# A feature matrix laid out slot by slot: 27 dot-product operands 128 bytes apart instead of side by side

## The chip, the cores and the metric

The kernel runs on one core of one Trainium2 chip. The metric is device time in microseconds (us), lower is better. TensorE has two levels of granted clock, 1.2 and 2.4 GHz, and a profile gives the granted clock as a share of the upper one.

## What is computed

A recommendation model's upper part, for 2048 samples, each with 27 feature vectors of 128 numbers: a dense one and one row from each of 26 tables, picked by an index.

```python
combined = jnp.concatenate([dense_output[:, None, :], embeddings], axis=1)      # 2048 x 27 x 128
interactions = jnp.einsum('bfd,bgd->bfg', combined, combined)                   # 27 x 27 per sample
z = jnp.concatenate([dense_output, interactions[:, iu, ju]], axis=1)            # upper triangle, 351 pairs
h = jnp.concatenate([z, dense_output], axis=1)
h = jnp.maximum(h @ W_top1 + b_top1, 0.0)                                       # 607 -> 512
h = jnp.maximum(h @ W_top2 + b_top2, 0.0)                                       # 512 -> 256
y = h @ W_top3                                                                  # 256 -> 1
```

## The kernel before

The samples are worked through in 16 tiles of 128, and in 8 pairs of tiles of 256. All is float32. The order on every engine is written out by hand, and semaphores tie the engines together.

- **Fetched rows.** Of the 26 tables, 17 are gathered row by row: GpSimd (POOL) issues one indirect DMA for each table and tile (`fetch`, line 276), in five groups of 4, 4, 4, 4 and 1, into `rows`, which has two buffers. The buffer of tile t may be written again once TensorE has turned the same group of tile t-2. Four more tables are gathered in this way in the first two tiles alone. That makes 16 x 17 + 2 x 4 = 280 gathers.
- **Turned rows.** TensorE turns each 128x128 block of rows (`turn_rows`, line 305) into `turn_ps`, so that the 128 numbers of a vector lie in the partitions, and ScalarE (ACT) copies a group into `feat` (`place_rows`, line 634).
- **Picked rows.** The other nine tables are small. DVE makes one-hot matrices (line 507), TensorE multiplies them with the tables, split in two parts (`pick`, line 344), and ScalarE copies the result into `staged` (line 627), slot by slot for 256 samples. `place_staged` (line 645) copies it from there to `feat`, with 6 or with 4 slots at a time.
- **Dot products.** `feat` holds, for each of two tiles, 128 samples x 27 slots, with the slots innermost. `gram_blocks` (line 319) multiplies each sample's 128x27 block by itself: 32 matmuls to a block of 32 samples, four blocks to a tile. Four samples in a row go to the four groups of 32 output partitions (`gram_ps[s * SUB:s * SUB + F, ...]`). A float32 matmul shows as two weight loads (LDWEIGHTS) and two MATMULs in the trace, so a block has 64 of each, and the whole run 16 x 4 x 64 = 4096.
- **Behind that.** ScalarE takes `gram_ps` to `gram` (`keep_gram`, line 654), DVE transposes it in 32x32 blocks (lines 534 and 535) and copies the diagonals into `pairs` (line 540). TensorE turns those (line 330), and DVE copies them to `zt` (line 545). Layers one and two (lines 355, 357 and 372) are TensorE's, the score DVE's.

In the main loop (pairs 2 to 7, tiles 2 to 13) TensorE's row for one tile mixes four gram blocks, five groups of turns, four or five picks, and the layers of an earlier pair. The last pair's order ends with four gram blocks of tile 15, the last turns of pairs, and both layers.

Of the kernel before, what the change touches and what calls it, by code (L numbers as in the profile page):

```python
# [5 lines left out]
F32 = mybir.dt.float32  # L6
# [4 lines left out]
ACT = mybir.ActivationFunctionType  # L11

P = 128
# [6 lines left out]
F = len(SLOTS)  # L20
# [4 lines left out]
SUB = 32  # L25
QUADS = P // SUB
# [18 lines left out]
BANKS = 2  # L45
# [4 lines left out]
def turn_no(t, g):  # L50

    return t * NG + g + min(t + 1, 2)


def pick_no(i, o):
    return o if i == 0 else N0 + (i - 1) * NS + o


def staged_no(t):

    return max(1, 2 * t)
# [18 lines left out]
def tower(nc, dense_t, ids_fetched, ids_selected, tables, padded, w1_pairs, w1_dense, w2, w3, b1, b2, out):  # L80
# [10 lines left out]
    with ExitStack() as ctx:  # L91
        def sb(name, shape, dt):
            return ctx.enter_context(nc.sbuf_tensor(name, shape, dt))

        def psum(name, shape):
            return ctx.enter_context(nc.psum_tensor(name, shape, F32))
# [20 lines left out]
        ids_b = sb("ids_b", [P, NS, N], I32)  # L117
        onehot = sb("onehot", [P, RING, CHUNKS, N], F32R)
        staged = sb("staged", [P, S0, N], F32)
        feat = sb("feat", [P, 2, P, F], F32)  # L120

        gram = sb("gram", [P, F, SUB], F32)
        z = sb("z", [P, F + K_MAX, SUB], F32)
# [11 lines left out]
        turn_ps = psum("turn_ps", [P, BANKS, 512])  # L135
# [157 lines left out]
        def _(pe):  # L293
# [14 lines left out]
            def gram_blocks(t, c):  # L308

                u, k = t % 2, t * GRAMS + c  # L310
                if c == 0:
                    pe.wait_ge(turn_taken, turn_no(t, NG - 1) + 1)
                    pe.wait_ge(staged_taken, staged_no(t))
                if k >= 2:
                    pe.wait_ge(gram_taken, k - 1)
                for j in range(GB):
                    for s in range(QUADS):
                        p = (c * GB + j) * QUADS + s
                        m = pe.matmul(gram_ps[s * SUB:s * SUB + F, c % 2, j * F:(j + 1) * F],  # L319
                                      feat[:, u, p, :], feat[:, u, p, :], start=True, stop=True)  # L320
                m.then_inc(grammed, 1)

            def turn_pairs(t):
# [71 lines left out]
            for c in range(GRAMS):  # L395
                gram_blocks(0, c)
                turn_rows(1, c - 1)
                pick(1, c)
# [6 lines left out]
            turn_rows(1, 4)  # L405

            gram_blocks(1, 0)
            pick(1, 8)
            for c in range(1, GRAMS):
                gram_blocks(1, c)  # L410
                turn_rows(2, c - 1)
# [6 lines left out]
            for i in range(1, NP - 1):  # L418
                t = 2 * i
# [37 lines left out]
            i, t = NP - 1, NT - 2  # L457
# [158 lines left out]
        def _(act):  # L616
# [12 lines left out]
            def place_rows(t, g):  # L629

                a, b = (S0 - NE, S0) if g < 0 else GROUPS[g]
                k = turn_no(t, g)
                act.wait_ge(turned, k + 1)
                act.activation(feat[:, t % 2, :, a:b],  # L634
                               turn_ps[:, k % BANKS, 0:(b - a) * P].rearrange("d (s p) -> d p s", p=P), ACT.Copy)\
                    .then_inc(turn_taken, 1)

            def place_staged(t, part):

                i, u = t // 2, t % 2  # L640
                a, b = (HEAD, S0) if part else (0, HEAD)
                act.wait_ge(pick_taken, pick_no(i, b - 2) + 1)
                if part == 0:
                    act.wait_ge(staged_in, 16 * (i + 1))
                act.activation(feat[:, u, :, a:b],  # L645
                               staged[:, a:b, u * P:(u + 1) * P].rearrange("d s p -> d p s"), ACT.Copy)\
                    .then_inc(staged_taken, 1)

            def keep_gram(t, c):
# [14 lines left out]
            make_high(1)  # L664
            keep_pick(0, 0)
            place_rows(0, -1)
            make_high(2)
            keep_pick(0, 1)
            place_rows(0, 0)
            place_rows(0, 1)  # L670
            make_high(3)
            keep_pick(0, 2)
# [3 lines left out]
            place_rows(0, 3)  # L676
            keep_pick(0, 4)
            place_staged(0, 0)
            place_rows(0, 4)
            make_high(5)  # L680
            place_staged(1, 0)
            for c in range(GRAMS):
                keep_gram(0, c)
# [11 lines left out]
            keep_gram(1, 0)  # L695
            keep_pick(1, 8)
            place_staged(2, 0)
            for c in range(1, GRAMS):
                keep_gram(1, c)
# [6 lines left out]
            for i in range(1, NP - 1):  # L706
                t = 2 * i
# [37 lines left out]
            i, t = NP - 1, NT - 2  # L745
# [61 lines left out]
```

## Time and profile before

| | |
|---|---|
| median of 3 runs | 386.98 us (385.04 to 387.7) |
| the profiled execution's own time | 387.44 us |
| its span, from first to last instruction | 385.6 us |
| mean granted TensorE clock | 0.946 |
| TensorE matmuls busy | 329.0 us (85%) |
| TensorE weight loads busy | 296.7 us (77%) |
| GpSimd busy | 267.6 us (69%) |
| VectorE busy | 255.8 us (66%) |
| ScalarE busy | 157.5 us (41%) |

The engines are PE (matmuls of TensorE), PEld (its weight loads, which lie beside the matmuls), DVE (VectorE), ACT (ScalarE), POOL (GpSimd) and SP (SyncE, which issues direct DMAs). Busy time is the union of an engine's instructions. Register, branch and DMA-issuing instructions are not counted as busy, and the busy share is a mean over stages with different limits. Records of matmuls are pipelined and lie over one another, so that the mean time of one is longer than its share of the busy time.

### The profile page before, as it was taken

The page shows a single profiled execution, that of the slowest core. Times are in us where ns is not written, and L with a number is a line of the kernel's source. Part 1 is how long each engine was busy: PE and PEld are TensorE (multiplying, and loading weights), DVE is VectorE, ACT ScalarE, POOL GpSimd, SP SyncE. Part 2 cuts the span into 40 slices and gives each one's busy share as a digit, 9 for nine tenths or more (in the row PEclk, how much of TensorE's full clock was granted, in tenths as well). Part 3 has the DMA queues.
Part 4 walks back from the last instruction along what each step waited for, and adds up shares of the span by engine and source line. Part 5 has one row for each costly group of instructions (what it writes and reads, how often), then busy time and mean ns, then how long its engine had stood idle before and what let it go on. Part 6 is the DMA issues. An engine that isn't in the chain of part 4 may idle for free.

```text
span 385.6 us, 13516 instructions
## 1 busy us (share of the span) xinstructions
PE 329.0 (85%) x5897; PEld 296.7 (77%) x5897; DVE 255.8 (66%) x679; ACT 157.5 (41%) x286; POOL 267.6 (69%) x287
## 2 busy tenths in 40 slices
PE   0737786679869999889996999999979999996986
PEld 0637776568759998788995998899969998984765
DVE  5998895857563988548772897669772977542142
ACT  1346541165324544416352353536342633463210
POOL 6777777777777777777777777777777777776000
PEclk9987898889998999989998999999998999998799
DMA  7959449624353243423654243425472222221000
GB/s 181 266 113 243 144 132 238 151 57 86 90 105 89 51 107 91 114 59 70 111 80 111 57 101 74 126 68 83 94 120 67 58 66 69 56 57 50 16 3 1
DMA packets 24343, 37.18 MB, mean 96 GB/s; under 512 B 6381, under 2 KB 18045, under 8 KB 24284
## 3 DMA queue, kind: packets, MB, share of 16 engines
q1 hardware_dynamic: 15324, 17.95, 21.6%
q0 software_dynamic: 8960, 18.37, 18.3%
q8 instruction: 47, 0.77, 0.8%
q14 instruction: 12, 0.10, 0.1%
HBM read 36.28 MB, written 0.01 MB: 94 GB/s over the span
## 4 chain that ended last, share of the span: by engine, by line
POOL 44%; PE 30%; issue 14%; DMA 9%; DVE 1%; POOLq 0%; ACT 0%
POOL rows L276 42%; PE pick_ps L344 10%; DMA rows<-tbl,idx 9%; PE mlp_ps L355 4%; PE gram_ps L319 4%; PE turn_ps L305 4%; PE mlp_ps L372 3%; POOL zt L276 2%; PE mlp_ps L357 1%; PE pick_ps L372 1%; PE pick_ps L355 1%; DMA idx<-ids_fetched 0%; PE pick_ps L357 0%; PE pairs_ps L330 0%; POOLq L91 0%
## 5 line engine op out<-in xcount | busy, mean ns | idle before, releaser
L276 POOL DMA_INDIRECT rows<-tbl,idx x272 | 259.1, 953 | 82.9 <-issue 80.2
L507 DVE TENSOR_SCALAR onehot<-ids_b,row_id 128x256 fp32r<-128x256 int32 x544 | 171.1, 386 | 37.7 <-PE pick_ps L344 33.8
L344 PE MATMUL pick_ps<-onehot,parts 128*128 128x256 f32 x1088 | 157.0, 300 | 15.7 <-DVE parts L524 11.0
L344 PEld LDWEIGHTS pick_ps<-onehot,parts 128*128 128x128 f32 x1088 | 144.5, 203 | 17.1 <-issue 16.0
L305 PE MATMUL turn_ps<-ident,rows 128*128 128x128 f32 x272 | 48.5, 297 | 28.5 <-DMA rows<-tbl,idx 28.0
L627 ACT ACTIVATE staged<-pick_ps 128x256 f32<-128x256 f32 x68 | 26.0, 383 | 95.7 <-PE pick_ps L344 95.2
L634 ACT ACTIVATE feat<-turn_ps 128x512 f32<-128x512 f32 (+1 forms) x82 | 51.6, 632 | 33.1 <-PE turn_ps L305 32.7
L319 PEld LDWEIGHTS gram_ps<-feat 128*27 128x27 f32 x4096 | 45.3, 106 | 19.6 <-issue 12.2
L305 PEld LDWEIGHTS turn_ps<-ident,rows 128*128 128x128 f32 x272 | 32.2, 147 | 34.3 <-DMA rows<-tbl,idx 31.2
L319 PE MATMUL gram_ps<-feat 128*27 128x27 f32 x4096 | 53.8, 195 | 4.9 <-ACT feat L634 4.6
L355 PE MATMUL mlp_ps<-zt,weights 117*128 117x256 f32 x168 | 42.3, 388 | 1.0 <-DVE zt L545 1.0
L645 ACT ACTIVATE feat<-staged 128x768 f32<-128x768 f32 (+1 forms) x30 | 40.6, 1376 | 0.2
L654 ACT ACTIVATE gram<-gram_ps 128x216 f32<-128x216 f32 x64 | 22.3, 349 | 30.3 <-PE gram_ps L319 28.5
L355 PEld LDWEIGHTS mlp_ps<-zt,weights 117*128 117x128 f32 x168 | 29.7, 190 | 4.6 <-DVE zt L545 1.2
L553 DVE TENSOR_TENSOR h<-mlp_ps,b2s 128x256 f32<-128x256 f32 x12 | 5.1, 425 | 36.6 <-PE mlp_ps L372 36.6
L661 ACT ACTIVATE h<-mlp_ps,b1s 128x256 f32<-128x256 f32 x28 | 13.3, 475 | 37.7 <-PE mlp_ps L357 37.7
L545 DVE COPY zt<-pairs_ps 117x384 f32<-117x384 f32 x16 | 13.8, 864 | 21.3 <-PE pairs_ps L330 21.3
L534 DVE STREAM_TRANSPOSE z<-gram 128x864 f32<-128x864 f32 x16 | 17.1, 1069 | 16.1 <-ACT gram L654 16.1
L372 PE MATMUL mlp_ps<-weights,h 128*128 128x256 f32 x96 | 23.6, 390 | 0.0
L372 PEld LDWEIGHTS mlp_ps<-weights,h 128*128 128x128 f32 x96 | 17.8, 195 | 2.0
L357 PE MATMUL mlp_ps<-zt,weights 128*128 128x256 f32 x56 | 16.7, 379 | 0.0
L540 DVE COPY pairs<-z 128x351 f32<-128x351 f32 x16 | 12.9, 806 | 0.6
(38 smaller groups left out, 125.2 us busy)
## 6 DMA issues: line engine op xcount, KB each, us to landing
ids_b<-ids_selected SPq DMA_DIRECT2D x68, 128.0 KB, 6.3
weights<-padded SPq DMA_DIRECT2D x9, 512.0 KB, 6.1
rows<-tbl,idx POOLq DMA_INDIRECT x272
staged<-dense_t SPq DMA_DIRECT2D x8, 128.0 KB
zt<-dense_t SPq DMA_DIRECT2D x8, 128.0 KB, 2.4
weights<-w_pairs SPq DMA_DIRECT2D x1, 702.0 KB
h<-w_dense SPq DMA_DIRECT2D x2, 256.0 KB, 5.6
weights<-w SPq DMA_DIRECT2D x1, 512.0 KB
```

What stands on the lines that cost most here:

```text
L276: pool.indirect_dma_start(to, None, tables[table], bass.IndirectOffsetOnAxis(ap=idx[:, t, n:n + 1], axis=0))\
L305: m = pe.transpose(turn_ps[:, k % BANKS, n * P:(n + 1) * P], source, ident[:, :])
L319: m = pe.matmul(gram_ps[s * SUB:s * SUB + F, c % 2, j * F:(j + 1) * F], feat[:, u, p, :], feat[:, u, p, :], start=True, stop=True)
L344: m = pe.matmul(pick_ps[:, k % 2, 0:N], parts[:, o, q, c * D:(c + 1) * D], onehot[:, k % RING, c, :], start=(c == 0 and q == 0), stop=(c = ...
L355: pe.matmul(ps, w1z[:, c, n * P:(n + 1) * P], zt[0:ZK, c, :], start=(c == 0), stop=False)
L357: pe.matmul(ps, w1d[:, n * P:(n + 1) * P], zt[:, ZC, :], start=False, stop=True).then_inc(hidden, 1)
L372: m = pe.matmul(ps, h1[:, c, u * P:(u + 1) * P], w2s[:, c, :], start=(c == 0), stop=(c == C1 - 1))
L507: t = dve.tensor_scalar(onehot[:, k % RING, c, :], ids_b[:, o, :], row_id[:, c:c + 1], None, ALU.is_equal)
L627: act.activation(staged[:, 1 + o, :], pick_ps[:, k % 2, 0:N], ACT.Copy).then_inc(pick_taken, 1)
L634: act.activation(feat[:, t % 2, :, a:b], turn_ps[:, k % BANKS, 0:(b - a) * P].rearrange("d (s p) -> d p s", p=P), ACT.Copy)\
L645: act.activation(feat[:, u, :, a:b], staged[:, a:b, u * P:(u + 1) * P].rearrange("d s p -> d p s"), ACT.Copy)\
L654: act.activation(gram[:, :, c * GB:(c + 1) * GB], gram_ps[:, c % 2, 0:GB * F].rearrange("p (j g) -> p g j", j=GB), ACT.Copy)\
```

## The change

`feat` gets another layout. Before, the 27 slots of a sample lay side by side (a step of 4 bytes), and samples 108 bytes apart. Now the 128 samples of a tile stand in four blocks of 32; in a block the slots follow one another, and in a slot the 32 samples. So the 27 columns which a gram matmul loads as weights, and the same 27 which it streams, are 128 bytes apart. The two copies of ScalarE that write `feat` now run over 32 samples innermost, side by side in both their source and their target. The buffer's size, the number of instructions on each engine, their order and their semaphores are the same.

```diff
-        feat = sb("feat", [P, 2, P, F], F32)
+        feat = sb("feat", [P, 2, QUADS, F, SUB], F32)
...
                         m = pe.matmul(gram_ps[s * SUB:s * SUB + F, c % 2, j * F:(j + 1) * F],
-                                      feat[:, u, p, :], feat[:, u, p, :], start=True, stop=True)
+                                      feat[:, u, p // SUB, :, p % SUB], feat[:, u, p // SUB, :, p % SUB], start=True, stop=True)
...
-                act.activation(feat[:, t % 2, :, a:b],
-                               turn_ps[:, k % BANKS, 0:(b - a) * P].rearrange("d (s p) -> d p s", p=P), ACT.Copy)\
+                act.activation(feat[:, t % 2, :, a:b, :],
+                               turn_ps[:, k % BANKS, 0:(b - a) * P].rearrange("d (s q c) -> d q s c", q=QUADS, c=SUB),
+                               ACT.Copy)\
...
-                act.activation(feat[:, u, :, a:b],
-                               staged[:, a:b, u * P:(u + 1) * P].rearrange("d s p -> d p s"), ACT.Copy)\
+                act.activation(feat[:, u, :, a:b, :],
+                               staged[:, a:b, u * P:(u + 1) * P].rearrange("d s (q c) -> d q s c", c=SUB),
+                               ACT.Copy)\
```

On ScalarE, in the second half of a pair in the main loop, the kernel before has these instructions (L634 is `place_rows`, L645 `place_staged`, L654 `keep_gram`, L627 the copy of a pick; a shape is partitions x steps of the access pattern):

```order
L654 ACTIVATE gram<-gram_ps 128x27x8
L634 ACTIVATE feat<-turn_ps 128x128
L627 ACTIVATE staged<-pick_ps 128x256
L645 ACTIVATE feat<-staged 128x128x4
L654 ACTIVATE gram<-gram_ps 128x27x8
L634 ACTIVATE feat<-turn_ps 128x128x4
L645 ACTIVATE feat<-staged 128x128x6
```

The changed kernel has, in the same place (L645 and L654 have become L646 and L656):

```order
L656 ACTIVATE gram<-gram_ps 128x27x8
L634 ACTIVATE feat<-turn_ps 128x4x32
L627 ACTIVATE staged<-pick_ps 128x256
L646 ACTIVATE feat<-staged 128x4x128
L656 ACTIVATE gram<-gram_ps 128x27x8
L634 ACTIVATE feat<-turn_ps 128x4x128
L646 ACTIVATE feat<-staged 128x4x192
```

Nothing has moved: the same seven instructions with the same number of elements, now walked as 4 blocks with the samples innermost, where before the innermost step was 4 or 6 slots of one sample.

On TensorE the rows of that stretch, from the gram block to the next turns, read the same before and after; the step between the columns is not in them:

```order
L319 MATMUL gram_ps<-feat 27x27 x32
L305 MATMUL turn_ps<-ident,rows 128x128 x4
L355 MATMUL mlp_ps<-zt,weights 128x256 x3
L357 MATMUL mlp_ps<-zt,weights 128x256
L344 MATMUL pick_ps<-onehot,parts 128x256 x16
```

So TensorE's queue is what it was, and only what each of its gram matmuls reads has moved.

## Rows read from the trace of the kernel before

**Rows 1.** The page: the span and each engine's busy time.

```profile
span 385.6 us, 13516 instructions
PE 329.0 (85%) x5897; PEld 296.7 (77%) x5897; DVE 255.8 (66%) x679; ACT 157.5 (41%) x286; POOL 267.6 (69%) x287
```

**Rows 2.** Waits: who waited for whom, us in total, times, longest.

```profile
POOL rows L276 <- issue: 80.2, 263, 0.3
PEld turn_ps L305 <- DMA rows<-tbl,idx: 31.2, 15, 5.0
PE turn_ps L305 <- DMA rows<-tbl,idx: 28.0, 14, 4.8
PE gram_ps L319 <- ACT feat L634: 4.6, 3, 2.3
POOL rows L276 <- PE turn_ps L305: 2.7, 9, 0.3
```

**Rows 3.** Timeline of POOL, its first and last gathers: start, duration, idle before.

```profile
2.83 1.10 POOL L276 DMA_INDIRECT zt<-tbl,idx  x1 [1.27 <-DMA idx<-ids_fetched]
4.24 0.94 POOL L276 DMA_INDIRECT zt<-tbl,idx  x1 [0.30 <-issue]
...
353.81 0.95 POOL L276 DMA_INDIRECT rows<-tbl,idx  x1 [0.30 <-issue]
```

**Rows 4.** Windows: stretch, length, busy by engine, clock, DMA share, GB/s.

```profile
84.60:131.30 46.70, 41.93 (x746) 38.08 (x748) 29.32 (x82) 18.98 (x35) 35.41 (x38) 0.93 0.38 86
131.30:175.50 44.20, 41.44 (x745) 37.50 (x744) 30.04 (x86) 18.84 (x35) 33.52 (x36) 0.96 0.34 87
175.50:219.50 44.00, 40.72 (x749) 37.17 (x749) 30.10 (x86) 18.94 (x35) 33.20 (x36) 0.96 0.46 88
219.50:259.50 40.00, 39.34 (x745) 35.92 (x745) 30.36 (x86) 18.89 (x35) 30.29 (x32) 1.00 0.39 91
259.50:303.00 43.50, 40.80 (x747) 37.39 (x746) 30.05 (x86) 18.84 (x35) 32.91 (x35) 0.96 0.48 88
303.00:342.70 39.70, 39.26 (x749) 35.98 (x749) 27.86 (x78) 18.90 (x35) 29.95 (x33) 1.00 0.23 61
342.70:356.30 13.60, 9.97 (x292) 7.91 (x291) 4.11 (x7) 6.44 (x11) 9.31 (x10) 0.92 0.22 55
356.30:385.60 29.30, 24.21 (x344) 19.40 (x344) 7.57 (x18) 5.24 (x12) 0.00 (x0) 0.91 0.02 7
```

**Rows 5.** Timeline of PE behind the last gathers.

```profile
355.15 1.68 PE L305 MATMUL turn_ps<-ident,rows 128*128 128x128 f32 x5 [3.59 <-DMA rows<-tbl,idx]
356.63 2.77 PE L355 MATMUL pick_ps<-zt,weights 117*128 117x256 f32 x6
359.19 1.06 PE L357 MATMUL pick_ps<-zt,weights 128*128 128x256 f32 x2
360.18 0.90 PE L319 MATMUL gram_ps<-feat 128*27 128x27 f32 x64
...
362.94 0.74 PE L319 MATMUL gram_ps<-feat 128*27 128x27 f32 x64
...
365.85 1.30 PE L319 MATMUL gram_ps<-feat 128*27 128x27 f32 x128
```

**Rows 6.** Groups by line and shape: count, busy us, mean ns, idle before.

```profile
L319 PE MATMUL gram_ps<-feat 128*27 128x27 f32 x4096 | 53.8, 195 | 4.9 <-ACT feat L634 4.6
L634 ACT ACTIVATE feat<-turn_ps 128x512 f32<-128x512 f32 x66 | 45.0, 682 | 33.1 <-PE turn_ps L305 32.7
L627 ACT ACTIVATE staged<-pick_ps 128x256 f32<-128x256 f32 x68 | 26.0, 383 | 95.7 <-PE pick_ps L344 95.2
L645 ACT ACTIVATE feat<-staged 128x768 f32<-128x768 f32 x16 | 25.5, 1594 | 0.0
L645 ACT ACTIVATE feat<-staged 128x512 f32<-128x512 f32 x14 | 15.8, 1127 | 0.2
L620 ACT ACTIVATE parts<-h 128x1024 fp32r<-128x1024 f32 x7 | 7.4, 1058 | 10.9 <-DVE h L520 10.9
L634 ACT ACTIVATE feat<-turn_ps 128x128 f32<-128x128 f32 x16 | 6.8, 426 | 0.0
```

**Rows 7.** Windows of the gram matmuls alone (PE, PEld, clock): three blocks.

```profile
84.60:85.60 1.00, 0.96 (x64) 0.86 (x64) 0.50 0.22 66
151.60:152.60 1.00, 0.93 (x64) 0.75 (x64) 1.00 0.15 29
362.90:363.70 0.80, 0.74 (x64) 0.63 (x64) 1.00 0.00 0
```

**Rows 8.** Chain of waits: start, duration; a pick, and a float32 layer one.

```profile
104.35 1.89 PE pick_ps L344 x16
...
106.35 1.30 PE mlp_ps L355 x6
```

## The prediction

> **What bounds the kernel now.** I read the page's busy shares first [rows 1]. TensorE stands highest at 85%, which makes it look like the bound. The waits say otherwise [rows 2]: GpSimd, 69% busy, has no wait of its own but 0.3 us of issue before each gather, 263 times; where TensorE's turn is named as the releaser, 9 times, the idle time is the same 0.3 us. TensorE, on the other hand, waits 28.0 us for gathered rows. The timeline of GpSimd closes the case [rows 3]: the first gather begins at 2.83 us, the last ends at 353.81 + 0.95 = 354.76 us, and there are 280 of them, so one each 351.9 / 280 = 1.26 us, which is the 0.95 us of one and the 0.30 us before it. GpSimd runs without a pause, and all of that is independent of `feat`.
>
> TensorE is a close second. From the first loop round to the last, 84.6 to 342.7 us, six stretches of eight gram blocks each [rows 4] take 258.1 us, while a stretch with full clock and hardly a wait takes 39.7 us (the one from 303.0, 39.26 us busy). Six of those are 238.2 us, so TensorE could do the loop 19.9 us sooner than the rows let it. That is its slack, 7.7%. The 34 gathers of a pair of tiles, 34 x 1.26 = 42.8 us, against 39.7 us of TensorE's work say the same.
>
> Then comes a tail. The last rows' turns start at 355.15 us after a wait of 3.59 us for the DMA [rows 5]. From 356.3 us to the end are 29.3 us, TensorE 24.21 us busy [rows 4]. In it lie the four gram blocks of tile 15, one at 360.18, one at 362.94 and two at 365.85 us: 0.90 + 0.74 + 1.30 = 2.94 us [rows 5], one after another with the layers' matmuls and on the path to the end. So the kernel's time is GpSimd's gathers, plus the tail, as long as TensorE keeps up.
>
> **ScalarE's copies.** These get a plain inner step. Contiguous copies of the same engine took 383 ns for 256 elements and 1058 ns for 1024 [rows 6], so (1058 - 383) / 768 = 0.88 ns an element. By that line 768 elements take 833 ns, 512 take 608 ns and 128 take 270 ns. The rows of now are 1594, 1127 (512 from `staged`), 682 (512 from `turn_ps`) and 426 ns [rows 6]. The saving: 16 x 0.76 = 12.2, 14 x 0.52 = 7.3, 66 x 0.074 = 4.9 and 16 x 0.156 = 2.5 us, together 26.9 us of ScalarE's 157.5. Its lower bound is nothing (the walk in 32-element runs might cost what the steps do now), its upper bound not much over 27 us. Nearly all of it lies beside other work: TensorE waits for ScalarE's `feat` 4.6 us in all, three times [rows 2], all ahead of the last rows. What is late next is the gathered row, which TensorE waits for anyway. In the tail TensorE turns to a layer for 3.5 us after the last turns, from 356.63 to 360.18 us [rows 5], and that covers the last `place_rows` (682 ns). Worth to the end: 0 us, and at most those 4.6 us, if the stretches in which they lie were on the path.
>
> **The gram matmuls.** Each reads 27 columns as weights and the same 27 as the moving operand, now with a new 128-byte step. No TensorE instruction of the trace reads with a step, so the price has to be bounded.
>
> What a block costs now: 53.8 us / 64 = 0.84 us [rows 6]. A single block is 0.74 us in its plainest form (362.9 us, clock 1.00), up to 0.96 us otherwise [rows 7]. At 64 pairs of load and matmul, less the 0.19 us that the last record stands alone (mean 195 ns [rows 6]), that is (0.74 - 0.19) / 64 = 8.6 ns a pair. One 27-column matmul at the rate of a float32 layer needs more: 1.30 us / 6 / 256 = 0.85 ns a column [rows 8], 23 ns for 27. So the four groups of output partitions work side by side. And the block at half the clock (84.6 us, clock 0.50) took 0.96 us [rows 7], not twice 0.74 us: the array's own pace is hidden at full clock, and a twofold slowdown of each stream costs 0.22 us.
>
> The lower bound is nothing, or a little below it: a block of 0.93 us at full clock holds time that the 0.74 us block does not, and a slower stream may hide that, -0.1 us. I have no reason for a larger gain, since a reader cannot be quicker with a step than without one.
>
> The upper bound comes from ScalarE, whose copy from `staged` reads neighbours 1024 bytes apart: (1594 - 1127) / 256 = 1.82 ns an element against 0.88 [rows 6], about twice. On TensorE 1.82 ns is 49 ns for 27 columns. There are four ways in which this can add up:
> - (a) One read per operand, the four groups side by side: 49 / 4 = 12.3 ns a pair, a block of 64 x 12.3 + 190 = 0.98 us, 0.14 us over the mean.
> - (b) As (a), but the float32 matmul reads its moving columns twice, for its two steps (0.85 ns a column against a pick's 1.89 us / 16 / 256 = 0.46 [rows 8]): 24.5 ns a pair, 1.76 us a block, +0.92 us.
> - (c) One reader for all four groups: 49 ns a pair, 3.33 us a block, +2.5 us.
> - (d) Both (b) and (c): 98 ns a pair, 6.5 us a block, +5.6 us.
>
> I take (a), for a row speaks for it: 8.6 ns a pair is less than 27 columns at a pick's 0.46 ns, 12.4 ns, so the groups are not fed through one stream of that pace, and the half-clock block shows that a halved stream is nearly hidden.
>
> The sum against the profiled execution's 387.44 us (span 385.6 and 1.8 around it): in the loop 8 x 0.14 = 1.1 us a pair of tiles, under the 42.8 - 39.7 = 3.1 us that it has to spare: 0. In the tail four blocks, 0.98 each where they took 2.94 together, so +1.0 us. ScalarE 0. That makes 388.4 us. The profiled execution lies 0.5 us over the median of 386.98 us, so **387.9 us** in the median's terms, 0.2% more. A free read would give 387.0.
>
> **The rivals.**
>
> *Slower, TensorE becomes the bound, by (b).* The point from which it decides: 48 blocks of the loop against 19.9 us of slack, 0.41 us a block more. Under (b) the loop is 238.2 + 48 x 0.92 = 282.4 us, +24.3. Between 342.7 us and the end eight blocks add 7.4 us, while the wait of 3.59 us goes, since the rows are there by then: +3.8. The four blocks before the loop add up to 3.7 us, half of it hidden behind waits for ScalarE: +2. Time: 387 + 30 = **417 us**. For it speaks that a float32 matmul takes two steps a column; against it, that nothing shows the column being read anew for the second. The chance: one in four to one in five.
>
> *Much slower, by (c) or (d).* The same sum with 2.5 us: the loop 358, +100; the end 20 - 3.6, +16; before the loop 10, of which 7 count: **about 510 us**, and with 5.6 us about 690. Nothing in the trace shows how many columns that do not touch each other can be read at once from one partition; that all four groups read the same buffer speaks for it, the 8.6 ns against it, so it gets a little less than (b).
>
> The Trainium skill bears on this case (Advanced Engine Details and Errata, Memory Cachelines): SBUF is read in lines of 16 bytes, at least two hits in a line are needed to cover the access latency, and a new line for each access is slower. The copy from `staged` agrees, 1.82 against 0.88 ns an element [rows 6]; for the gram matmuls the rule would make every column a new line, and how much of that the four streams hide it leaves to (a), (b) and (c), at the times worked out above.
>
> *Faster, ScalarE gives way.* If TensorE's loop were held by `feat` rather than by rows, up to 4.6 us would go: **383 us**. Against it stands GpSimd, which never pauses [rows 3]; and the change does nothing to it.
>
> *The change doesn't do what it says:* the copies could stay at 682 and 1594 ns with runs of 32; the time would be as in the forecast, as ScalarE is covered.
>
> **How the numbers follow.** What a measurement of this kernel can tell from no change is about 1%, 3.9 us. Chances: the forecast with its neighbours from free to +0.4 us a block (385 to 390 us) 0.55; (b) and what lies between it and the bound (391 to 425 us) 0.23; (c) and (d), 0.18; faster by over 1%, 0.04. So faster 0.04, same 0.55, slower 0.41. The likeliest case's own range is 385 to 390 us. The range that holds 8 in 10 leaves out (c) and (d) and a time under 383.5: 383.5 to 425 us.
>
> **What the profile after would show.** The copies from `staged` near 0.83 and 0.61 us, those from `turn_ps` near 0.61 us, ScalarE busy some 130 us: right or wrong for the first step. The gram blocks at 0.8 to 1.0 us, L319 busy about 63 us (64 x 0.98): right for (a); about 110 us would be (b), over 200 us (c). GpSimd's last gather still at 354 us, with 0.3 us before each, and the wait for gathered rows on TensorE still 20 us or more in all: right for the bound. If TensorE no longer waits for rows and GpSimd's gathers show waits for turns or end later, TensorE has become the bound and the forecast is wrong. It would be wrong above all if a stepped read of weights or of the moving columns costs more than 0.41 us a block.

## The result

The changed kernel is slower. Against the kernel before on the same chip the ratio of times is **1.072, 95% interval [1.064, 1.081]**; the profiled execution took 415.50 us (span 413.7) where the one before took 387.44. Two of its four runs took 431.4 and 433.5 us, at a mean clock of 0.951 in place of 0.971 and 0.978, and stay out of the ratio, though they raise the plain median to 423.45 us.

The page of the profile after, its first lines:

```profile
span 413.7 us, 13516 instructions
PE 371.8 (90%) x5897; PEld 343.5 (83%) x5897; DVE 268.4 (65%) x679; ACT 155.6 (38%) x286; POOL 292.0 (71%) x287
```

TensorE is 42.8 us busier than in [rows 1], and GpSimd 24.4 us, though no instruction of GpSimd was touched. The groups by line and shape tell which:

```profile
L276 POOL DMA_INDIRECT rows<-tbl,idx x272 | 283.5, 1042 | 82.9 <-issue 81.4 <-PE turn_ps L305 1.5
L319 PE MATMUL gram_ps<-feat 128*27 128x27 f32 x4096 | 104.8, 274 | 3.0 <-ACT feat L634 3.0
L634 ACT ACTIVATE feat<-turn_ps 128x512 f32<-128x512 f32 x66 | 43.1, 654 | 24.8 <-PE turn_ps L305 23.8
L627 ACT ACTIVATE staged<-pick_ps 128x256 f32<-128x256 f32 x68 | 39.0, 574 | 104.9 <-PE pick_ps L344 104.9
L646 ACT ACTIVATE feat<-staged 128x768 f32<-128x768 f32 x16 | 14.3, 892 | 0.0
L646 ACT ACTIVATE feat<-staged 128x512 f32<-128x512 f32 x14 | 8.8, 630 | 0.2
```

Against [rows 6]: the gram matmuls went from 53.8 to 104.8 us, 1.64 us a block, +0.80 us. The copies from `staged` fell from 1594 and 1127 to 892 and 630 ns, near the forecast's 833 and 608, which saves 18.2 us. But `staged<-pick_ps`, whose code and buffers the change leaves alone, rose from 383 to 574 ns a copy, and took back 13.0 us of that.

The windows, cut at the first gram block of each round of the loop (columns as in [rows 4]):

```profile
88.90:136.40 47.50, 47.40 (x748) 44.13 (x752) 30.95 (x84) 18.67 (x35) 36.23 (x38) 0.96 0.39 84
136.40:182.20 45.80, 45.80 (x748) 42.74 (x752) 31.86 (x86) 18.80 (x35) 35.74 (x34) 1.00 0.33 81
182.20:227.90 45.70, 45.70 (x748) 42.56 (x751) 32.59 (x86) 18.31 (x35) 35.34 (x35) 1.00 0.40 84
227.90:273.50 45.60, 45.60 (x750) 42.55 (x753) 31.92 (x87) 18.37 (x35) 35.23 (x35) 1.00 0.32 82
273.50:324.40 50.90, 46.46 (x748) 43.03 (x750) 31.42 (x86) 18.42 (x35) 40.24 (x36) 0.97 0.30 77
324.40:370.00 45.60, 45.60 (x750) 42.52 (x752) 29.53 (x79) 18.62 (x35) 35.23 (x35) 1.00 0.21 57
370.00:413.70 43.70, 38.28 (x635) 32.63 (x635) 13.44 (x25) 12.08 (x23) 6.87 (x8) 1.00 0.07 17
```

Where a round took 39.7 to 46.7 us [rows 4], four of the six now take 45.6 to 45.8 us with TensorE busy for all of it. TensorE has become the bound of those rounds. The time lost: 4.3 us before the loop (it begins at 88.9 in place of 84.6), 23.0 in it (281.1 against 258.1), 0.8 behind it (43.7 against 42.9), together the 28.1 us between the spans.

The fifth round is 5 us longer than its neighbours. The timelines of GpSimd and of TensorE show how:

```profile
277.15 0.99 POOL L276 DMA_INDIRECT rows<-tbl,idx  x1 [0.30 <-issue]
278.45 4.92 POOL L276 DMA_INDIRECT rows<-tbl,idx  x1 [0.30 <-issue]
283.68 1.50 POOL L276 DMA_INDIRECT rows<-tbl,idx  x1 [0.30 <-issue]
...
375.52 0.98 POOL L276 DMA_INDIRECT rows<-tbl,idx  x1 [0.30 <-issue]
```

```profile
277.73 1.63 PE L319 MATMUL gram_ps<-feat 128*27 128x27 f32 x64
...
283.50 1.64 PE L319 MATMUL gram_ps<-feat 128*27 128x27 f32 x64
...
305.89 1.11 PE L305 MATMUL turn_ps<-ident,rows 128*128 128x128 f32 x4 [4.44 <-DMA rows<-tbl,idx]
```

One gather, begun while a gram block ran, took 4.92 us in place of 0.94, the next 1.50, and rows that came late made TensorE wait 4.44 us. Over the run the last gather ends at 379.0 us, where it was 354.8: GpSimd too lost 24 us, without a wait for TensorE over 0.3 us.

The chain of work that ended last says where that counts. It runs over GpSimd's gathers up to 117 us, over TensorE from 123 to 260 us, over the gathers again up to 298.7 us, and from 305.9 us to the end over TensorE, which waits for no gathered row after that. Some of its pieces:

```profile
47.93 2.86 POOL rows L276
...
117.29 5.29 DMA rows<-tbl,idx
123.28 1.88 PE pick_ps L344 x16
...
278.45 4.92 POOL rows L276
...
298.73 7.12 DMA rows<-tbl,idx
305.89 1.11 PE turn_ps L305 x4
```

So the loss has two roads. In five of the six rounds it is the longer gram blocks. Ahead of the loop and in the fifth round it is late rows: what gathers took over 0.95 us each adds up to 5.1 us before 88.9 us, against 1.7 us before 84.6 in the kernel before.

### The profile page after: what moved, and what is told of

It is laid out like the page before. It is cut to its first block, busy times and chain, and to the rows that moved or that the text cites. A ratio compares the mean times of both kernels' runs of the same rounds, so it can differ in the third digit from the quotient of the medians.

```text
span 413.7 us, 13516 instructions
## 1 busy us (share of the span) xinstructions
PE 371.8 (90%) x5897; PEld 343.5 (83%) x5897; DVE 268.4 (65%) x679; ACT 155.6 (38%) x286; POOL 292.0 (71%) x287
## 4 chain that ended last, share of the span: by engine, by line
PE 57%; POOL 29%; issue 9%; DMA 3%; DVE 1%; ACT 0%
POOL rows L276 27%; PE pick_ps L344 18%; PE gram_ps L319 16%; PE mlp_ps L355 7%; PE turn_ps L305 6%; PE mlp_ps L372 4%; DMA rows<-tbl,idx 3%; PE mlp_ps L357 2%; POOL zt L276 2%; PE pick_ps L355 1%; PE pick_ps L372 1%; PE pairs_ps L330 1%; PE pick_ps L357 0%; DMA idx<-ids_fetched 0%; DVE z L534 0%
## 5 line engine op out<-in xcount | busy, mean ns | idle before, releaser
L276 POOL DMA_INDIRECT rows<-tbl,idx x272 | 283.5, 1042 | 82.9 <-issue 81.4
L507 DVE TENSOR_SCALAR onehot<-ids_b,row_id 128x256 fp32r<-128x256 int32 x544 | 178.0, 412 | 54.4 <-PE pick_ps L344 50.7
L344 PE MATMUL pick_ps<-onehot,parts 128*128 128x256 f32 x1088 | 153.3, 295 | 14.2 <-DVE parts L524 10.9
L344 PEld LDWEIGHTS pick_ps<-onehot,parts 128*128 128x128 f32 x1088 | 141.3, 199 | 15.5 <-issue 14.3
L319 PEld LDWEIGHTS gram_ps<-feat 128*27 128x27 f32 x4096 | 97.9, 195 | 15.5 <-issue 9.7
L319 PE MATMUL gram_ps<-feat 128*27 128x27 f32 x4096 | 104.8, 274 | 3.0 <-ACT feat L634 3.0
L627 ACT ACTIVATE staged<-pick_ps 128x256 f32<-128x256 f32 x68 | 39.0, 574 | 104.9 <-PE pick_ps L344 104.9
L634 ACT ACTIVATE feat<-turn_ps 128x512 f32<-128x512 f32 (+1 forms) x82 | 47.3, 580 | 24.8 <-PE turn_ps L305 23.8
L305 PEld LDWEIGHTS turn_ps<-ident,rows 128*128 128x128 f32 x272 | 31.9, 146 | 22.4 <-DMA rows<-tbl,idx 18.5
L656 ACT ACTIVATE gram<-gram_ps 128x216 f32<-128x216 f32 x64 | 22.5, 352 | 55.7 <-PE gram_ps L319 54.8
L663 ACT ACTIVATE h<-mlp_ps,b1s 128x256 f32<-128x256 f32 x28 | 16.7, 595 | 43.2 <-PE mlp_ps L357 43.2
L646 ACT ACTIVATE feat<-staged 128x768 f32<-128x768 f32 (+1 forms) x30 | 22.3, 770 | 0.2
```

What stands on the lines that cost most here:

```text
L276: pool.indirect_dma_start(to, None, tables[table], bass.IndirectOffsetOnAxis(ap=idx[:, t, n:n + 1], axis=0))\
L305: m = pe.transpose(turn_ps[:, k % BANKS, n * P:(n + 1) * P], source, ident[:, :])
L344: m = pe.matmul(pick_ps[:, k % 2, 0:N], parts[:, o, q, c * D:(c + 1) * D], onehot[:, k % RING, c, :], start=(c == 0 and q == 0), stop=(c = ...
L507: t = dve.tensor_scalar(onehot[:, k % RING, c, :], ids_b[:, o, :], row_id[:, c:c + 1], None, ALU.is_equal)
L627: act.activation(staged[:, 1 + o, :], pick_ps[:, k % 2, 0:N], ACT.Copy).then_inc(pick_taken, 1)
L634: act.activation(feat[:, t % 2, :, a:b, :], turn_ps[:, k % BANKS, 0:(b - a) * P].rearrange("d (s q c) -> d q s c", q=QUADS, c=SUB), ACT.Copy)\
```

## The experiments

### Undoing one half at a time

**The reads put back, the copies kept** (`columns_flat`):

```diff
+        columns = feat[:, :, :, :, :].rearrange("d u q f c -> d (u q f c)").rearrange("d (u p f) -> d u p f", u=2, f=F)
...
-                                      feat[:, u, p // SUB, :, p % SUB], feat[:, u, p // SUB, :, p % SUB], start=True, stop=True)
+                                      columns[:, u, p, :], columns[:, u, p, :], start=True, stop=True)
```

> The changed kernel, but the gram matmuls read 27 neighbouring numbers (a flat view of the same buffer) for weights and moving operand, as before the change; ScalarE's copies stay in the new layout. It leaves out the right pairing of samples: the columns multiplied are not those of one sample. If the loss is all in the stepped reads: L319 back to 0.84 us a block, gathers back to 0.95 us each, 386 to 388 us, same as before. If the new copies of ScalarE had a part in it, over 391 us.

Measured: 386.9 us, ratio 1.003 [0.9999, 1.0061]. The gram matmuls are back at 53.9 us:

```profile
L320 PE MATMUL gram_ps<-feat 128*27 128x27 f32 x4096 | 53.9, 193 | 3.7 <-ACT feat L635 3.0 <-issue 0.4
L635 ACT ACTIVATE feat<-turn_ps 128x512 f32<-128x512 f32 x66 | 39.5, 598 | 34.4 <-PE turn_ps L306 33.8
L647 ACT ACTIVATE feat<-staged 128x768 f32<-128x768 f32 x16 | 13.4, 838 | 0.0
```

The whole loss is the stepped reads. And with copies at 838 and 598 ns, as cheap as forecast (833 and 608), nothing is gained: ScalarE was covered.

**The reads changed, the old copies kept** (`old_copies_stepped`): the kernel before, its gram matmuls reading with a 128-byte step through a view of the same buffer.

```diff
+        columns = feat[:, :, :, :].rearrange("d u p f -> d (u p f)").rearrange("d (u q f c) -> d u q f c", u=2, q=QUADS, f=F)
...
-                                      feat[:, u, p, :], feat[:, u, p, :], start=True, stop=True)
+                                      columns[:, u, p // SUB, :, p % SUB], columns[:, u, p // SUB, :, p % SUB], start=True, stop=True)
```

> The kernel before with its own copies of ScalarE, and the gram matmuls reading with a 128-byte step from the same buffer (the columns multiplied are not those of one sample). If ScalarE is covered, as predicted: the same 415 us as the changed kernel, though ScalarE is 20 us or more busier. If the cheap copies gave something back: 2 to 5 us over the changed kernel.

Measured: 417.8 to 430.0 us, ratio 1.087 [1.080, 1.094]; the profiled execution took 424.7 us, with gram matmuls of 105.0 us. By the ratios that is 1.4% over the changed kernel, where "nothing" and "2 to 5 us" had been expected. The two intervals overlap, and the two kernels were timed on different occasions, so whether the cheap copies give back 2 to 5 us beside the stepped reads stays open.

### Which of the two reads

`weights_stepped` and `moving_stepped` use the view of `columns_flat` for one operand alone:

```diff
-                                      feat[:, u, p // SUB, :, p % SUB], feat[:, u, p // SUB, :, p % SUB], start=True, stop=True)
+                                      feat[:, u, p // SUB, :, p % SUB], columns[:, u, p, :], start=True, stop=True)
```

```diff
-                                      feat[:, u, p // SUB, :, p % SUB], feat[:, u, p // SUB, :, p % SUB], start=True, stop=True)
+                                      columns[:, u, p, :], feat[:, u, p // SUB, :, p % SUB], start=True, stop=True)
```

> Only the weight load reads with the 128-byte step, the moving operand reads 27 neighbours (the products are not those of one sample). Now 22.2 ns a pair of load and matmul with both stepped, 8.6 with none. Theory A (four streams, each 1.64 ns a column, the moving columns read twice): 27 x 1.64 / 4 = 11 ns, a block of 0.9 to 1.0 us, time near 390. Theory B (one common reader for weights and moving, 54 lines in 22.2 ns): 27 x 0.41 + 3 = 14 ns, a block of 1.1 us, near 395 us. Theory C (each side has a limit of its own of a line in 0.82 ns): 22 ns, 1.6 us a block, near 415 us as now.

> Only the moving operand reads with the 128-byte step, the weights read 27 neighbours (the products are not those of one sample). Theory A: 22 ns a pair, as in the changed kernel, 1.6 us a block, near 415 us. Theory B: 14 ns, 1.1 us a block, near 395 us. Theory C: 22 ns, near 415 us.

Measured: 392.7 us, ratio 1.019 [1.015, 1.024], and 391.3 us, 1.015 [1.010, 1.019]. From the start of one pair (a weight load and its matmul) to the next, within a block, it is 17.6 and 17.0 ns on the mean. The group of each, weights first:

```profile
L320 PE MATMUL gram_ps<-feat 128*27 128x27 f32 x4096 | 85.1, 231 | 3.0 <-ACT feat L635 3.0
```

```profile
L320 PE MATMUL gram_ps<-feat 128*27 128x27 f32 x4096 | 84.4, 262 | 3.3 <-ACT feat L635 3.0 <-issue 0.4
```

All three theories missed: A wanted 11 and 22 ns, B 14 and 14, C 22 and 22. The two sides cost alike, so the moving columns are not read twice where the weights are read once. And with one side stepped the other engines are nearly untouched: `staged<-pick_ps` has a mean of 389 ns in `weights_stepped`, against 574 with both.

### How far apart

The block of samples is the one knob: with blocks of n samples the columns are 4n bytes apart.

```diff
-        feat = sb("feat", [P, 2, QUADS, F, SUB], F32)
+        feat = sb("feat", [P, 2, P // 2, F, 2], F32)
...
-                                      feat[:, u, p // SUB, :, p % SUB], feat[:, u, p // SUB, :, p % SUB], start=True, stop=True)
+                                      feat[:, u, p // 2, :, p % 2], feat[:, u, p // 2, :, p % 2], start=True, stop=True)
```

The copies follow; the other sizes have 4, 16 or 128 in place of 2.

> The changed kernel with blocks of 2 samples in place of 32: the 27 columns are 8 bytes apart, two of them in 16 bytes. Theory of shared reads by line (54 new 16-byte lines a pair of load and matmul in 22.2 ns, 0.41 ns each, for all readers together): 28 lines, 11.5 ns a pair, a block of 0.9 us, 386 to 389 us, other engines' copies beside a gram block at their plain pace. Rival (any step above 4 bytes costs as much): 1.6 us a block, 415 us.

> Blocks of 4 samples: columns 16 bytes apart, the smallest step with a new 16-byte line for every column. Theory by line: as at 128 bytes, 22.2 ns a pair, 1.63 us a block, 413 to 430 us, and copies beside a gram block at half pace. Rival (the cost grows with the step, by the banks it spreads over): clearly under 1.63 us a block.

> One block of 128 samples, slot by slot: columns 512 bytes apart. Theory by line: as at 128 bytes, 1.63 us a block, 413 to 430 us. Rival (cost grows with the step): above 1.8 us a block, over 430 us.

And then, with those three known, 64 bytes, and two steps just beside the powers of two, made by padding a slot's samples:

```diff
-        feat = sb("feat", [P, 2, QUADS, F, SUB], F32)
+        feat = sb("feat", [P, 2, P // 32, F, 36], F32)
...
-                act.activation(feat[:, t % 2, :, a:b, :],
+                act.activation(feat[:, t % 2, :, a:b, 0:32],
...
-                act.activation(feat[:, u, :, a:b, :],
+                act.activation(feat[:, u, :, a:b, 0:32],
```

> Blocks of 16 samples, columns 64 bytes apart, between 16 bytes (13.9 ns a pair, 1.11 us a block) and 128 (22.2 ns, 1.64 us). Theory of banks: half as many columns fall in one bank as at 128 bytes, so 14 to 18 ns a pair, 389 to 398 us, and copies beside a gram block clearly under 755 ns, 384 to 450. Rival (a threshold between 16 and 64 bytes, above which all is as at 128): 22 ns, 413 us.

> The changed kernel with a slot's 32 samples padded to 36, so the 27 columns are 144 bytes apart (nine times 16) instead of 128 (eight times 16). Theory of banks (a new 16-byte line for each column costs 13.9 ns a pair as at 16 bytes; the rest, to 22.2 ns at 128 and 32.4 ns at 512 bytes, is readers that meet in few banks, because the step is a power of two): 14 ns a pair, a block of 1.1 us, 387 to 391 us, copies of ScalarE beside a gram block near 384 ns. Rival (the cost grows with the distance between columns): at least the 22.2 ns and 1.63 us of 128 bytes, 413 us or more, copies at half pace.

> Slot by slot with 128 samples padded to 132, columns 528 bytes apart (33 times 16) instead of 512. Theory of banks: 14 ns a pair, 387 to 391 us, where 512 bytes took 480.8. Rival (distance): 32 ns a pair, about 480 us.

| step in bytes | ratio to the kernel before | gram busy, us | a block, us | ns a pair | `staged<-pick_ps` mean, ns | gather mean, ns |
|---|---|---|---|---|---|---|
| 4 (before) | 1 | 53.8 | 0.84 | 10.4 | 383 | 953 |
| 8 | 0.999 [0.996, 1.003] | 54.2 | 0.85 | 10.4 | 384 | 954 |
| 16 | 1.006 [1.003, 1.009] | 70.9 | 1.11 | 14.0 | 385 | 958 |
| 64 | 1.011 [1.004, 1.017] | 80.1 | 1.25 | 16.4 | 393 | 953 |
| 128 (the change) | 1.072 [1.064, 1.081] | 104.8 | 1.64 | 22.2 | 574 | 1042 |
| 144 | 1.005 [1.003, 1.008] | 72.0 | 1.13 | 14.4 | 386 | 956 |
| 512 | 1.246 [1.236, 1.257] | 147.3 | 2.30 | 32.4 | 1308 | 1231 |
| 528 | 1.006 [1.003, 1.010] | 70.7 | 1.10 | 14.0 | 385 | 954 |

(A block is gram busy / 64. Nanoseconds a pair are the mean distance of two starts within a block; they hold the 0.2 us pauses that some of the quicker blocks have, and leave out four waits, at 8 and 16 bytes, of over half a microsecond. The gather's mean is over the 272 into `rows`.)

The lines of 512 and of 528 bytes side by side:

```profile
L276 POOL DMA_INDIRECT rows<-tbl,idx x272 | 334.9, 1231 | 82.9 <-issue 80.2 <-PE turn_ps L305 2.7
L319 PE MATMUL gram_ps<-feat 128*27 128x27 f32 x4096 | 147.3, 322 | 3.0 <-ACT feat L634 3.0
L627 ACT ACTIVATE staged<-pick_ps 128x256 f32<-128x256 f32 x68 | 88.9, 1308 | 105.2 <-PE pick_ps L344 105.2
```

```profile
L276 POOL DMA_INDIRECT rows<-tbl,idx x272 | 259.4, 954 | 82.9 <-issue 82.0 <-PE turn_ps L305 0.9
L319 PE MATMUL gram_ps<-feat 128*27 128x27 f32 x4096 | 70.7, 228 | 3.1 <-ACT feat L634 3.1
L627 ACT ACTIVATE staged<-pick_ps 128x256 f32<-128x256 f32 x68 | 26.2, 385 | 106.4 <-PE pick_ps L344 106.4
```

So there are two prices. The first is paid when every column starts a new 16 bytes (8 bytes are free, 16 are not; nothing between was tried): gram busy time rises by 0.4 us at 8 bytes, where two columns share them, and by 17.1 us at 16. It is 14 ns a pair, and 528 bytes pay no more than 16 do. The theory by line, as I had written it, put all 22 ns on this and was wrong. The second comes with steps of 64, 128 and 512 bytes and is gone at 144 and 528, so it does not go by the distance. Those three are powers of two and also multiples of 64; a step like 192 bytes would tell the two apart, and was not run. What is shown is that 16 bytes of padding a slot take the ratio from 1.246 to 1.006 at 512 bytes, and from 1.072 to 1.005 at 128. (The padding also makes `feat` larger and moves the buffers behind it; no run moves them alone.) An explanation that would fit, and that no run here shows: the columns of eight reads at a time (four groups, two operands) fall into few banks of the buffer and wait for one another, and other engines that want the same banks wait with them.

### One group at a time

`one_group_stepped` exchanges the two inner loops, so that eight samples in a row use the same 32 output partitions; `one_group_flat` does so with the contiguous view.

```diff
-                for j in range(GB):
-                    for s in range(QUADS):
+                for s in range(QUADS):
+                    for j in range(GB):
```

> The changed kernel with its two inner loops exchanged: eight samples in a row go to the same 32 output partitions, then the next eight to the next, so that the four groups no longer work side by side. Theory (each group reads a stepped column in about 1.7 to 2.6 ns, and only together do the four come to the common limit of 0.41 ns a line): 45 to 90 ns a pair, a block of 3 to 6 us, 510 us or more, but copies of ScalarE beside a gram block are back at their plain pace (384 ns, not 755) and the gathers at 0.95 us. Rival (one common reader does 27 columns in 22.2 ns whatever the group): 22 to 30 ns a pair, and the copies still slow.

> The exchanged loops of the run with one group at a time (43.2 ns a pair on average, about 50 between pairs of one group), with contiguous reads as control (it leaves out the right pairing of samples). Theory (a stream alone reads a stepped column in 1.8 ns, load and matmul each 49 ns where they take turns): contiguous pairs of one group 25 to 35 ns apart, a block of 1.7 to 2.2 us. Rival (the exchange alone makes the 43 ns, through what a group must finish before its next load): again 43 ns, 2.7 us.

Measured, one run each: 486.3 us with 43.2 ns a pair, and 408.5 us with 23.8 ns. Between pairs of one group the distance is mostly 48 to 57 ns stepped, against 27 to 28 ns contiguous. Both theories had the kind right and the size too high: the stepped block is 2.9 us where 3 to 6 were expected, and the time 486 us where it was 510 or more; the contiguous block is 1.69 us, just under the expected 1.7 to 2.2. The stepped one, then the flat one:

```profile
L276 POOL DMA_INDIRECT rows<-tbl,idx x272 | 258.6, 951 | 132.9 <-issue 75.9 <-PE turn_ps L305 57.0
L319 PE MATMUL gram_ps<-feat 128*27 128x27 f32 x4096 | 187.8, 217 | 3.1 <-ACT feat L634 3.1
L627 ACT ACTIVATE staged<-pick_ps 128x256 f32<-128x256 f32 x68 | 26.1, 383 | 105.2 <-PE pick_ps L344 105.2
```

```profile
L277 POOL DMA_INDIRECT rows<-tbl,idx x272 | 259.3, 953 | 83.0 <-issue 80.5 <-PE turn_ps L306 2.4
L320 PE MATMUL gram_ps<-feat 128*27 128x27 f32 x4096 | 107.9, 189 | 3.1 <-ACT feat L635 3.1
L628 ACT ACTIVATE staged<-pick_ps 128x256 f32<-128x256 f32 x68 | 26.0, 382 | 102.6 <-PE pick_ps L345 102.6
```

The first says that one group alone takes some 52 ns a pair with a 128-byte step, 1.9 ns for each of the 27 columns as load and matmul lie side by side, and hinders nobody: the copies take 383 ns and the gathers 951. The four streams must meet for that. The second is a control: its gram matmuls are busy 107.9 us, 3 us more than in the changed kernel, its gathers are at their plain pace, and it takes 408.5 us where the changed kernel takes 415.4. So the longer matmuls alone account for some 21 of the 28 us, and about 7 us come by way of the hindered engines. That agrees with the chain above: 3.4 us of slower gathers ahead of the loop, and a fifth round some 5 us longer than its neighbours. It is one run of another order of matmuls, so the split is an estimate.

## Why the prediction went as it did

The range, 383.5 to 425 us, holds the time, and slower had 0.41. That was luck: it reached so far up for the sake of (b), whose reason is wrong. The forecast itself, 387.9 us and no change, was wrong. By its own steps:

- **What bounds the kernel**: right. GpSimd without a pause, and 19.9 us of slack for TensorE, with 0.41 us a block as the point from which it decides. Four runs lie around that point and fit it: +0.27 and +0.28 us a block (16 and 144 bytes) cost 0.5 to 0.6%, of which the tail's four blocks make 0.3%; +0.41 (64 bytes) 1.1%; +0.49 (`weights_stepped`) 1.9%.
- **ScalarE's copies, 26.9 us less and none of it on the path**: right for the copies by themselves (`columns_flat`: 838 and 598 ns, ratio 1.003). In the changed kernel ScalarE's busy time fell by 1.9 us only, 157.5 to 155.6, since other copies grew. That term of the forecast was missed.
- **The choice of (a)**: this is the step that failed, with its block of 0.98 us, +0.14; measured are 1.64 us, +0.80. Its price, 12.3 ns a pair from ScalarE's 1.82 ns an element, is near the price of a new 16 bytes for each column: 14.0 ns at 16 and at 528 bytes, and one group's 1.9 ns a column. Even that is +0.27 us a block, twice the forecast's. The other +0.53 it left out: four groups side by side, each with two stepped reads, can stand in each other's way. I took the half-clock block [rows 7] for proof that a halved stream is hidden; it slows the array, and not the reads. The block at half clock is 1.63 us now too, no longer than the mean: the reads set it.
- **The rival (b), 417 us**: its sum fits by luck, its reason doesn't. It had +0.92 us a block, loop +24.3, end +3.8, before the loop +2; measured +0.80, and +23.0, +0.8 and +4.3. But the moving operand is not read twice; the two operands cost the same. And with +0.80 the loop alone gives 48 x 0.80 - 19.9 = 18.5 us by that working; the rest is, nearly all, the fifth round and its wait of 4.44 us for late rows, which no rival had.
- **(c) and (d)**: out, 49 and 98 ns a pair against 22.2.
- **The rule weighed there**, of 16-byte lines (the Trainium skill, Advanced Engine Details and Errata, Memory Cachelines): the runs agree with it: 8 bytes, two columns to a line, are free (+0.4 us of gram busy time), and 16 bytes are not (+17.1 us). That was the warning, and I let a row of another kind outweigh it.
- **GpSimd's gathers as independent of `feat`**: wrong. They grew from 953 to 1042 ns on the mean.

## What to carry to other kernels

Before an operand of TensorE gets a step, look at whether two of its elements still share 16 bytes; if not, expect a price, here 1.8 to 1.9 ns an element for one stream, which four streams side by side hid only in part. If a step must be, keep it off 64, 128 or 512 bytes: a pad of 4 floats a slot, to 9 times 16 bytes, took the ratio from 1.072 back to 1.005 here, and 33 times 16 bytes did as well. And when an engine that the change doesn't touch gets slower, look for what ran beside it.

## What the hardware showed that I had not expected

- **TensorE's reads can slow other engines.** Of the 68 `staged<-pick_ps` copies, the 34 that lie beside a gram block had a median of 755 ns at a 128-byte step and 2267 ns at 512 bytes, against 384 where none runs. VectorE's additions of line 553 had 803 and 1965 ns beside one, against 425. The copies read PSUM and write another buffer of SBUF than the one that TensorE reads. One of them, and the block beside it:

```profile
152.44 0.81 ACT L627 ACTIVATE staged<-pick_ps 128x256 f32<-128x256 f32 x1 [1.29 <-PE pick_ps L344]
```

```profile
152.33 1.61 PE L319 MATMUL gram_ps<-feat 128*27 128x27 f32 x64
```

  The Trainium skill (SBUF — State Buffer, Who interferes with whom) has TensorE and ScalarE never waiting for anyone, and the pair of ports that VectorE shares with GpSimd as the only place of contention. These runs differ, and the measurement decides: ScalarE was slowed, and the cause was TensorE's stepped reads, since the copies are back at 384 ns in `columns_flat`.
- **A gather can take five times its time**, 4.92 us in place of 0.94, and stay slow when the gram block that it began beside has ended (277.73 + 1.63 = 279.4 us, the gather at 278.45 + 4.92 = 283.4 us). In this kernel it took VectorE as well as TensorE, by a count over its trace. Of the 280 gathers of the changed kernel, 75 lie beside a gram block and beside VectorE's one-hot instructions: their mean is 1268 ns, 20 of them took over 1.2 us and 8 over 2 us. The 20 that lie beside a gram block while VectorE is idle took 1.02 us at most, and the 92 that lie beside one-hots alone 1.03 us at most. During the gather of 4.92 us VectorE went through 16 one-hots without a pause:

```profile
277.88 4.67 DVE L507 TENSOR_SCALAR onehot<-ids_b,row_id 128x256 fp32r<-128x256 int32 x16
```

  In the kernel before, 58 gathers lie beside both, and none took over 1.18 us; at 512 bytes three of the 20 that lie beside a block with VectorE idle were slow too, up to 1.54 us. No run changes VectorE's part, and how a microsecond beside the block turns into four stays open.
- **The clock.** The mean granted clock rose from 0.946 to 0.971; TensorE had fewer pauses, and the four full rounds are at 1.00. It gave nearly nothing back in the gram blocks: one took 1.63 us at a granted clock of 0.50 and one 1.57 us at 1.00 (windows of the gram matmuls alone, as in [rows 7]):

```profile
152.30:153.90 1.60, 1.57 (x64) 1.50 (x64) 1.00 0.20 51
306.90:308.60 1.70, 1.63 (x64) 1.50 (x64) 0.50 0.18 53
```
